# Chunk sums as column-tiled fp32 products, with the slots of the pooling stage moved up

## What was changed

The sums read whole fp32 rows, which ScalarE now writes as one more copy of each transposed chunk into free blocks of `h`, and not the parts `xnh` and `xnl`. The 8 chunks go as two rounds of 4 products, each with 32 columns of weights in its own column tile of the array and its own 32 partitions of the bank. `E4` keeps 32 columns a chunk and needs no low part. The high and low parts of `Bs` and `Ws` are now made by full-height instructions with a factor a partition (`pick`), because the sum of chunk c now lies on the partitions from 32 (c mod 4) + 4 (c div 4) on. In the loop `mT` moves from slot 11 to 10, the broadcasts and exponentials from 13 to 11, the sums from 15 to 13, and what follows by one or two slots. Batch 0's transposed chunks move from the second layer of batch 0 to slots 2 to 4 of batch 1. The loop writes the prepared expert chunks to memory three steps later. In the tail ScalarE's order changes, and the two mask products stand ahead of the sums.

```diff
 FIRST_U = {1: [("ysum", oc) for oc in range(OC)], 3: [("x1", 0)], 5: [("x1", 1)],
-           7: [("attn",)], 8: [("xn", 0), ("xn", 1)], 10: [("xn", 2), ("xn", 3)], 12: [("score",)]}
+           7: [("attn",)], 9: [("score",)]}
+SLOT_0 = {2: [("xn", 0), ("xn", 1)], 3: [("xn", 2)], 4: [("xn", 3)]}
...
 SLOT = {2: [("x1", 0)], 3: [("x1", 1)], 5: [("attn",)], 6: [("xn", 0), ("xn", 1)], 7: [("score",), ("xn", 2)], 8: [("xn", 3)],
-        9: [("stats",)], 11: [("mT",)],
-        13: [("bc", 0), ("bc", 1), ("expE",), ("expB",), ("expM",), ("scan",), ("expPW", 0)], 15: [("sums",), ("total",)],
-        16: [("den",)], 18: [("rd", 0, BC), ("rd", BC, CH), ("expPW", 1)], **{19 + c: [("pool", c)] for c in range(CH)}}
+                9: [("stats",)],
+        10: [("mT",)], 11: [("bc", 0), ("bc", 1), ("expE",), ("expB",), ("expM",), ("scan",), ("expPW", 0)], 13: [("sums",), ("total",)],
+        14: [("den",)], 16: [("rd", 0, BC), ("rd", BC, CH), ("expPW", 1)], **{18 + c: [("pool", c)] for c in range(CH)}}
...
-    ("full", 1), ("expP", 0), ("hiP", 0), ("expG",), ("expO",), ("expW", 0), ("hiW", 0), ("sums",), ("expP", 1), ("hiP", 1),
-    ("full", 2), ("full", 3), ("expW", 1), ("hiW", 1)] + [("row", c) for c in SHARED_ROWS]
+    ("full", 1), ("full", 2), ("expP", 0), ("full", 3), ("expG",), ("expO",), ("hiP", 0), ("expW", 0), ("hiW", 0), ("sums",),
+    ("expP", 1), ("hiP", 1), ("expW", 1), ("hiW", 1)] + [("row", c) for c in SHARED_ROWS]
...
-                    if i == 17 + 4 * k:
+                    if i == 20 + 4 * k:
                         put_ex(b, k)
...
                 elif task[0] == "sums":
-                    pe.wait_ge(Elo, b)
-                    for c in range(CH):
-                        if b == NB and c in (0, 2):
-                            mask_chunks(b, c // 2)
-                        if c >= CT:
-                            wait_used(pe, b, place, ("xn", c - CT))
-                        nc.tensor.matmul(bank[:, :], E4[:, c, :], xnh[:, c, :], start=(c == 0), stop=False)
-                        last = nc.tensor.matmul(bank[:, :], E4[:, c, :], xnl[:, c, :], start=False, stop=(c == CH - 1))
+                    if b == NB:
+                        mask_chunks(b, 0)
+                        mask_chunks(b, 1)
+                    pe.wait_ge(Ehi, b)
+                    for m in range(2):
+                        if b == NB and m:
+                            pe.wait_ge(xfull_done, CT)
+                        else:
+                            pe.wait_ge(xnhi, (b - 1) * CH + CT * m + CT)
+                        for j in range(GROUPS):
+                            c = GROUPS * m + j
+                            row = xfull[:, c, :] if b == NB else row_of(c)
+                            last = nc.tensor.matmul(bank[32 * j:32 * j + 32, :], E4[:, c, :], row, start=m == 0, stop=m == 1,
+                                                    tile_position=(0, 32 * j))
...
+                    elif b < NB:
+                        if c == 0 and a == 0:
+                            act.wait_ge(fc2_done, fc2s(0, UNITS - 1, OC - 1))
+                        elif c == 0:
+                            act.wait_ge(hslo, splits_of_h(a, STEPS * SWEEPS - 1))
+                        last = hi(row_of(c), bank[:, :])
...
                 elif task[0] == "sums":
-                    hi(Bs[:, :], bank[:, :]).then_inc(sumhi, 1)
+                    if b == 1:
+                        act.wait_ge(pick_done, 1)
+                    nc.scalar.activation(Bs[:, :], bank[:, :], ACT.Copy, scale=pick[:, 2:3]).then_inc(sumhi, 1)
...
-                    lo(Bs[32:64, :], bank[32:64, :], Bs[32:64, :]).then_inc(used, 1)
+                    low_rows(Bs[:, :], bank[:, :], 0).then_inc(used, 1)
...
-                third = Ws[64:96, cs, :].rearrange("p c n -> p (c n)")
-                lo(third, Wf[64:96, cols], third).then_inc(Wlo, 1)
+                low_rows(Ws[:, cs, :].rearrange("p c n -> p (c n)"), Wf[:, cols], 1).then_inc(Wlo, 1)
```

More of the change, by code:

```diff
@@ L102, with slot_u @@
 SLOT_U = {0: [("score",), ("xn", 0)], 1: [("xn", 1)], 2: [("xn", 2)], 3: [("xn", 3)]}
+SLOT_0 = {2: [("xn", 0), ("xn", 1)], 3: [("xn", 2)], 4: [("xn", 3)]}
+def slot_u(b, s):
+    return (SLOT_U if b > 1 else SLOT_0).get(s, [])
 SLOT = {2: [("x1", 0)], 3: [("x1", 1)], 5: [("attn",)], 6: [("xn", 0), ("xn", 1)], 7: [("score",), ("xn", 2)], 8: [("xn", 3)],
-        9: [("stats",)], 11: [("mT",)],
-        13: [("bc", 0), ("bc", 1), ("expE",), ("expB",), ("expM",), ("scan",), ("expPW", 0)], 15: [("sums",), ("total",)],
-        16: [("den",)], 18: [("rd", 0, BC), ("rd", BC, CH), ("expPW", 1)], **{19 + c: [("pool", c)] for c in range(CH)}}
+                9: [("stats",)],
+        10: [("mT",)], 11: [("bc", 0), ("bc", 1), ("expE",), ("expB",), ("expM",), ("scan",), ("expPW", 0)], 13: [("sums",), ("total",)],
+        14: [("den",)], 16: [("rd", 0, BC), ("rd", BC, CH), ("expPW", 1)], **{18 + c: [("pool", c)] for c in range(CH)}}
 SLOT_EX = {2 * k + 4: k for k in range(PAIRS)}
@@ L109 @@
 SLOT_H = {25: 0, 26: 1, 27: 2}
-POOL_SLOT = {0: [("masks",)], 3: [("ex", 0)], 5: [("ex", 1)], 7: [("ex", 2)], 9: [("ex", 3)], 11: [("sums1",), ("ex", 4)],
-             13: [("ex", 5)], 14: [("sums2",)], 15: [("ex", 6)], 17: [("ex", 7)]}
-POOL_ROWS = {20 + c: c for c in range(CH)}
+POOL_SLOT = {0: [("masks",)], 3: [("ex", 0)], 5: [("ex", 1)], 7: [("ex", 2)], 9: [("ex", 3)], 10: [("sums1",)], 11: [("ex", 4)],
+             12: [("sums2",)], 13: [("ex", 5)], 15: [("ex", 6)], 17: [("ex", 7)]}
+POOL_ROWS = {19 + c: c for c in range(CH)}
 SW_SIDE = {1: [("t", 1, 3)], 4: [("t", 2, 0)], 5: [("t", 2, 1)], 6: [("t", 2, 2), ("evac", P1)], 7: [("t", 2, 3)],
@@ L169, in job_table @@
         for s in range(QUADS * BLOCKS):
-            jobs = [(b - 1, "u", task) for task in (SLOT_U.get(s, []) if b > 1 else [])]
+            jobs = [(b - 1, "u", task) for task in slot_u(b, s)]
             for key in jobs + [(b, "p", task) for task in SLOT.get(s, [])]:
@@ L303, in build @@
         W1h, W1l = sb("W1h", [P, DC, A], f32r), sb("W1l", [P, DC, A], f32r)
-        E4f = sb("E4", [P, CH * (P + 1)], f32r)
-        E4 = E4f[:, 0:CH * P].rearrange("p (c n) -> p c n", n=P)
+        E4f = sb("E4", [P, 2 * (P + GROUPS)])
+        E4 = E4f[:, 0:CH * 32].rearrange("p (c n) -> p c n", n=32)
         Bs = sb("Bs", [P, D], f32r)
@@ L334, in build @@
         rd = sb("rd", [P, CH])
+        pick = sb("pick", [P, 4])
         Pf = x1T[:, 0, 0:2, :].rearrange("p a n -> p (a n)")
@@ L369, in build @@
         th = [th2[:, 0, :], th2[:, 1, :]]
-        groups = E4f[:, :].rearrange("p (c n) -> p c n", n=P + 1)
-        x1h, x1l = [xnh[:, :CT, :], hr[:, 4, :, :]], [xnl[:, :CT, :], hr[:, 5, :, :]]
+        groups = E4f[:, :].rearrange("p (m q) -> p m q", q=P + GROUPS)[:, :, 0:P].rearrange("p m (j n) -> p m j n", n=32)
+        Ef2 = Ef[:, :].rearrange("p (m j) -> p m j", j=GROUPS)
+        x1h, x1l = [xnh[:, :CT, :], hr[:, 2, :, :]], [xnl[:, :CT, :], hr[:, 3, :, :]]
+        ROWS_AT = 4
         x1he = xch[:, T1:T1 + 2, :, :].rearrange("p a k n -> p (a k) n")
@@ L416, in build @@
         exp_done = sem("exp_done")
-        Ehi, Elo = sem("Ehi"), sem("Elo")
+        Ehi = sem("Ehi")
         P_in, PWhi, Plo, Wlo = sem("P_in"), sem("PWhi"), sem("Plo"), sem("Wlo")
@@ L421, in build @@
         sumhi = sem("sumhi")
+        pick_in, pick_sum, pick_done = sem("pick_in"), sem("pick_sum"), sem("pick_done")
         scaled, shared_row = sem("scaled"), sem("shared_row")
@@ L467, in one_of, with row_of @@
             return ap[bass.ds(b, 1)]
+        def row_of(c):
+            return h[:, ROWS_AT + c // CT, c % CT, :]
         def x1_split(b, place, t):
@@ L741, in mark, with mark2 @@
                     base=k * base, pattern=[[k * coef, count]], channel_multiplier=k * cm)
+            def mark2(ap, coef, count, cm, base=0):
+                return nc.gpsimd.affine_select(
+                    out=ap, in_=ap, compare_op=ALU.is_ge, fill=NEG,
+                    base=-base, pattern=[[-coef, CH // GROUPS], [0, count]], channel_multiplier=-cm)
             def sum_w1(p):
@@ L765, in sum_ex @@
                 nc.gpsimd.tensor_tensor(t[:, 1, :], t[:, 1, :], t[:, 5, :], ALU.subtract).then_inc(exsum, 1)
-            nc.gpsimd.memset(E4[:, 0:CT, :].bitcast(f32), 0.0).then_inc(zeros_done, 1)
+            nc.gpsimd.memset(Bs[:, :].bitcast(f32), 0.0).then_inc(zeros_done, 1)
             pool.dma_start(bcol[:, 0:NFIX], biases).then_inc(bias_in, 16)
@@ L780, in _ @@
                 pool.dma_start(bcol[:, R_EXP + b:R_EXP + b + 1], one_of(exp_b, e).rearrange("o p -> p o")).then_inc(expb_in, 16)
-            link(nc.gpsimd.memset(E4f[:, CT * P:].bitcast(f32), 0.0))
+            link(nc.gpsimd.memset(E4f[:, :], 0.0))
             link(nc.gpsimd.memset(FG[:, :], NEG))
@@ L787, in _ @@
             for gr in range(GROUPS):
-                link(nc.gpsimd.tensor_copy(rep[:, gr, 0:CH], sel[:, :]))
+                own = rep[32 * gr:32 * gr + 32, gr, 0:CH]
```

(53 more changed lines are left out.)

## What the kernel has to compute

```python
# x: (4, 1024, 512); one expert and one mask type (0, 1 or 2) for each of the 4 sequences
h = gelu(x @ fc1_w.T + fc1_b)                      # 2048 hidden
x = x + concat([h @ fc2_w.T + fc2_b, h @ We.T + be], -1)
attn_in = tanh(x @ W1 + b1)
scores = attn_in @ v
mask = (l <= j) if type == 0 else (l >= j) if type == 1 else (l != j)
p = softmax(where(mask, scores[None, :], -1e30), -1)
x = x + (p @ x) / cnt[:, None]
```

## Where the time went without the edit

| | |
|---|---|
| time, median of 3 runs | 745.09 us (744.84 to 747.31) |
| the profiled execution's own time | 744.4 us |
| span of its profile | 742.7 us |
| TensorE busy | 728.3 us (98%) |
| VectorE busy | 505.9 us (68%) |
| ScalarE busy | 411.9 us (55%) |
| GpSimd busy | 231.1 us (31%) |
| TensorE's share of the chain that ended last | 91% |
| granted TensorE clock, all slices | 9 tenths or more |

### Its profile

One profiled execution on the slowest core, in us unless ns is written; L12 is line 12 of the kernel. 1 busy time (PEld: TensorE's weight loads), 2 busy tenths in 40 slices (PEclk: granted clock), 3 DMA queues, 4 the chain that ended last, 5 costly groups with the idle time before them and its releaser, 6 DMA issues.

```text
span 742.7 us, 10102 instructions
## 1 busy us (share of the span) xinstructions
PE 728.3 (98%) x3330; PEld 595.0 (80%) x3330; DVE 505.9 (68%) x691; ACT 411.9 (55%) x620; POOL 231.1 (31%) x328
## 2 busy tenths in 40 slices
PE   8999999899999999999999999999999999999986
PEld 6788888687888888888888888888888888888865
DVE  6966586466365559996567557998466555997566
ACT  6865666352558744453566755445365874444365
POOL 3783452300253337000125435300025434700001
PEclk9999999999999999999999999999999999999999
DMA  6899998976698789876579778977559878967403
GB/s 227 293 376 305 378 331 297 370 244 209 192 297 267 252 245 345 262 225 195 172 210 309 254 248 260 360 220 194 166 171 294 270 250 247 297 199 221 139 1 113
DMA packets 141954, 183.93 MB, mean 248 GB/s; under 512 B 11200, under 2 KB 96720, under 8 KB 141904
## 3 DMA queue, kind: packets, MB, share of 16 engines
q1 hardware_dynamic: 137392, 181.18, 75.7%
q10 hardware_dynamic: 4352, 2.10, 1.0%
q0 software_dynamic: 160, 0.01, 0.0%
HBM read 130.82 MB, written 52.43 MB: 247 GB/s over the span
## 4 chain that ended last, share of the span: by engine, by line
PE 91%; issue 2%; DMA 2%; ACT 2%; DVE 2%; SPq 1%; POOL 0%; POOLq 0%; DVEq 0%
PE j L906 10%; PE j L905 10%; PE j L904 10%; PE hA L904 7%; PE hA L906 7%; PE hA L905 7%; PE hF L904 6%; PE hF L906 6%; PE hF L905 6%; PE y L904 4%; PE y L906 4%; PE y L905 4%; PE y L1067 2%; DMA w2c<-w2r 1%; DMA x1T<-in_x 1%
## 5 line engine op out<-in xcount | busy, mean ns | idle before, releaser
L1191 ACT ACTIVATE xch<-h 128x1024 fp32r<-128x1024 f32 x84 | 88.7, 1060 | 103.2 <-PE j L906 99.7
L906 PE MATMUL j<-xch,w1c 128*128 128x512 f32 x340 | 132.5, 390 | 0.0
L904 PE MATMUL j<-xch,w1c 128*128 128x512 f32 x340 | 132.4, 389 | 0.0
L905 PE MATMUL j<-xcl,w1c 128*128 128x512 f32 x340 | 132.4, 389 | 0.0
L1609 DVE TENSOR_TENSOR xcl<-h,xch 128x1024 fp32r<-128x1024 f32 x84 | 105.2, 1256 | 24.8 <-ACT xch L1191 24.7
L760 POOL TENSOR_TENSOR exS<-exS 128x128 f32<-128x128 f32 x32 | 20.6, 644 | 298.7 <-DMA exS<-in_experts_w 265.3
L904 PE MATMUL hA<-xch,w1c 128*128 128x512 f32 x224 | 89.2, 398 | 2.4 <-DVE xcl L1609 1.7
L906 PE MATMUL hA<-xch,w1c 128*128 128x512 f32 x224 | 87.5, 391 | 0.0
L905 PE MATMUL hA<-xcl,w1c 128*128 128x512 f32 x224 | 87.3, 390 | 0.0
L904 PE MATMUL hF<-xch,w1c 128*128 128x512 f32 x218 | 86.7, 398 | 0.2 <-issue 0.2
L906 PE MATMUL hF<-xch,w1c 128*128 128x512 f32 x218 | 85.2, 391 | 0.0
(11 more groups left out here) (329 smaller groups left out, 1379.8 us busy)
## 6 DMA issues: line engine op xcount, KB each, us to landing
w1c<-w1s SPq DMA_DIRECT2D x168, 256.0 KB, 4.1
w1c<-exs SPq DMA_DIRECT2D x120, 256.0 KB, 3.3
exs<-exo SPq DMA_DIRECT2D x32, 640.0 KB, 4.1
w1c<-w2k SPq DMA_DIRECT2D x48, 256.0 KB, 3.1
x1T<-in_x SPq DMA_DIRECT2D x36, 256.0 KB, 5.0
w1s<-w1c SPq DMA_DIRECT2D x8, 768.0 KB, 5.0
out_x<-stageh SPq DMA_DIRECT2D x24, 256.0 KB, 4.1
stageh<-in_fc_w SPq DMA_DIRECT2D x8, 512.0 KB, 6.3
```

The source lines that it names most:

```text
L904: nc.tensor.matmul(ps, ah, bh, start=first, stop=False, skip_group_check=onto)
L905: nc.tensor.matmul(ps, ah, bl, start=False, stop=False, skip_group_check=onto)
L906: return nc.tensor.matmul(ps, al, bh, start=False, stop=last, skip_group_check=onto)
L1191: return nc.scalar.activation(out_, in_, ACT.Copy)
```

## Expected

TensorE, busy for 98% of the span, was taken to bound the kernel. From 745.1 us, minus 4.5 for the sums, plus 0.6 for new waiting, tail 0, came 741.0 us, range 738.0 to 745.5.

## On the chip

Change in run time: +1.3%.

| | before | after |
|---|---|---|
| time, median | 744.97 us (744.1 to 747.31) | 755.37 us (754.88 to 756.34) |
| ratio | | 1.0133, 95% interval 1.0116 to 1.015 |
| span of the profile | 742.7 us | 753.1 us |
| TensorE busy | 728.3 us | 727.8 us |
| TensorE's share of the chain that ended last | 91% | 76% |

The account below looks back on a forecast made before the run.

Parts of the forecast that it names:

- The sums: Loop's sums: column-tiled fp32 products take 2.1 us a batch instead of 3.63, saving 1.5 us, 4.5 us over three batches.
- The closed-up slots: Loop: exponentials two slots earlier precede their quad's last additions and GELUs; about 0.2 us new waiting a batch, 0.6 in all.
- The tail: Tail: sums 1.5 us shorter, but row denominators get no earlier and two full copies may delay them; given 0.
- the denominators: Tail: row denominators come from GpSimd and VectorE, get no earlier; TensorE already idles 0.44 us for them.
- The other side: Sums: tiles don't overlap at 512 columns, 7.2 us, 3.6 more in each of four batches; near 760 us; slower 0.11.

## Afterwards

### Why the prediction was wrong

The prediction of 741.0 us summed a gain of 4.5 us in the sums, 0.6 us of new waiting in the loop and nothing in the tail.

**The sums: right in kind and size.** The step took the speed of column tiles from the scores' eight short products and expected 2.1 us a batch in place of 3.63. They took 1.86 us in the loop and 1.90 us in the tail. Counted between the MLP products on both sides, where nothing waited behind them, they take 2.42 us with their changeovers and 4.00 us before: 1.6 us a batch saved, 4.8 us in the loop. The step had left the changeovers out, and by its own figures the scores run 3.3 times faster (0.90 over 0.27 us), not 3.4; neither matters for the outcome. That the scores' ratio at 128 columns holds at 512 was assumed, and came out on the cautious side. The page "TensorE: Matmul & The Clock Gate" of the Trainium skill ("Measured speedup vs the span model") has 2.38 times for three column tiles of 512 columns. The rows here have four tiles; against the 7.2 us estimated untiled from the broadcasts of 128 columns, 1.86 us make about 3.9 times. No run here shows the case of three tiles.

**The closed-up slots: mis-sized by some twelve times, and this is the step that failed.** The prediction knew that the exponentials would come ahead of the last additions and GELUs of their quad (seven slots, of which slot 13 ends one), and gave the new waiting 0.2 us a batch, 0.6 us in all. The trace after shows 2.24, 2.49 and 2.44 us a batch in waits for VectorE's additions alone. Two parts were missed:
- The burst was placed right behind slot 11, as it stood right behind slot 13 before (slot 14's products from 228.19, the table load at 228.31). After the change slot 12's products start at 226.33 and the table load only at 227.88, 1.55 us behind them and not 0.12: ScalarE first does slot 11's GELUs, and those wait for VectorE. So the additions came at 234.60, and the product that needs them was due at about 234.1.
- The second half of the exponentials moved too, from behind slot 17's additions to ahead of them. The prediction never looked at it. It makes the wait at slot 19.

**The main cause of the measured outcome** is this position of the exponentials and low parts of `P` and `W` ahead of additions that TensorE's next products wait for. With both halves of them put back behind those additions, and the new sums kept, the kernel took 747.09 us in place of 755.37; with the second half alone put back, 751.11. With only VectorE's low parts of the first half behind the additions, and ScalarE's exponentials still ahead, it took 753.6: VectorE's order alone is the smaller part, and ScalarE's burst comes right behind it. From the other side, the kernel before with nothing but the new slots took 755.22 us, from 745.75, with its old sums. There the wait behind the sums is hidden by their length and a wait for weights stands in its place; with the expert chunks written three steps later that wait shrank from 4.5 to 0.9 us, and 752.23 us were left, 7.0 us above the kernel before. In the change the shorter sums only let TensorE come earlier to a wait for VectorE: the 1.6 us a batch were handed back as 1.12 to 1.58 us of listed idle before slot 14.

**Ahead of the loop: 3.5 us that the sum had no term for.** GpSimd's longer constants (its first sum at 46.54 us, 41.84 before) held ScalarE 3.40 us and TensorE 1.47 us. That is about half of it: with those first sums moved ahead of the longer constants the wait is gone from the trace. In the kernel's time it didn't show (754.8 us). The rest lies between the first layer's end and slot 5 of batch 1, where the transposed chunks of batch 0 were moved and TensorE waits for reloaded `w2c`: 1.4 us in the kernel before, 0.4 us in both kernels that kept its head, 1.9 us in the kernel after and 2.6 to 3.4 us in the others with its head. What makes those waits longer wasn't separated.

**The tail: right.** It was given 0 and came out within 0.1 us. TensorE leaves the sums at 737.82 and then waits 1.18 us for VectorE's low part of `P`, and 0.39 us for the denominators, which were as late as before. The prediction had named the denominators; the low part of `P` it had not.

**The other side: right direction for the wrong reason.** The strongest way to a slower kernel was given as tiles that don't overlap, 760 us. They overlap. The danger stood in the sentence on the slots, priced from one reading of ScalarE's burst and without following VectorE's list through it.

The loop's account: the six waits are 7.2 us by the profile and 8.1 us by the distance of starts, against the same places without a wait; the stretch of low clock told below is 1.6 us, and the sums give 4.8 us back. That makes 4.9 of the 6.9 us lost in the loop. Of the remaining 2.0 us, 1.1 us stand in short gaps in the middle of slots 16 and 18 of batches 1 and 3, places where some of the other kernels wait for weights, and the rest is spread in hundredths over all products; what ended these gaps stays open. Even with both halves late the loop gained 0.9 us and not 4.8: ScalarE's copies became the next hold, listed with 0.87, 0.69 and 0.69 us and worth 2.7 us by the distance of starts, 0.4 us stand in slot 18 of batch 1, and the rest is again spread.

### What to carry to other kernels

When work is moved up in a schedule of in-order engines, price it by the engine that waits inside it: write down, for each engine, what stands behind the moved instructions in its own list, and which product of the bottleneck is due for that. A saving on the bottleneck is worth only the distance to its next wait, so look at the slack of what follows before counting it. And a queue of DMA issues is such a list too: a put that waits for a late result keeps every load behind it from being issued.

### What the runs showed of the hardware

Sixteen column-tiled fp32 instructions of 128x32 weights and 512 columns took 1.86 us, though each has a record of 0.59 us. Against the 7.2 us estimated for them untiled, four column tiles overlap almost fully at this length.

The granted clock fell to its lower level, 1.2 GHz, for some 3.4 us in the middle of gapless products, once in the trace after. Stretches of TensorE in the kernel after, around the wait of 1.58 us; behind each engine's busy time stands the granted clock:

```profile
413.00:415.00 2.00, 1.02 (x4) 0.86 (x5) 1.53 (x3) 1.69 (x3) 1.48 (x3) 1.00 0.07 26
415.00:419.00 4.00, 4.00 (x12) 3.15 (x11) 1.97 (x5) 3.80 (x8) 0.00 (x0) 0.57 0.22 59
419.00:423.00 4.00, 4.00 (x19) 3.27 (x18) 1.01 (x2) 2.01 (x4) 1.87 (x4) 1.00 0.96 320
```

The clock is still full right behind the wait and falls about 1.4 us later; the products then start 0.43 us apart and not 0.227, and the difference to the kernel before grows from 9.45 to 11.08 us. The waits of 1.12 and 1.16 us in batches 1 and 3 had no such stretch. The five other stretches seen in the traces of this study began during or within 1.1 us behind waits of 1.63 to 2.37 us. But the length of the wait doesn't settle it. Two kernels had the same wait of 1.84 us in batch 1. The stretch behind it in the kernel with the second half late:

```profile
238.00:242.00 4.00, 4.00 (x12) 3.14 (x11) 1.81 (x4) 3.53 (x7) 0.00 (x0) 0.57 0.17 51
```

and in the kernel with GpSimd's sums early:

```profile
238.00:242.00 4.00, 4.00 (x19) 3.31 (x18) 2.16 (x5) 4.00 (x9) 0.00 (x0) 1.00 0.22 64
```

So a wait of TensorE can be followed by a stretch that costs 1.6 us more, and from these rows one can't say beforehand whether it will.
